# Fetching every 14th group's last tile of source rows row by row on SyncE in a graph network kernel

### What is the reference?

```python
msg  = relu(x[src] + edge_attr @ We.T + be)          # one row for each edge
aggr = segment_sum(msg, dst, num_segments=N)
h = (1.0 + eps) * x + aggr
h = relu(batchnorm(h @ W1.T + b1)) @ W2.T + b2
x = layernorm(x + relu(layernorm(h) + x))            # end of the first layer
y = segment_sum(take(x, src, axis=0) @ W, dst, num_segments=N) + x @ W_self
out = layernorm(x + y)
```

### What was edited?

In 13 of the 202 groups (25, 39, 53, ... 193) GpSimd gathers seven tiles and not eight. The 128 rows of the eighth tile come from SyncE: it loads the tile's 128 source numbers into `row_ix` (16 partitions of 8 numbers), loads eight of them at a time into its registers, and starts one DMA of one row (512 bytes) for each, at an address taken from the register. Ten rows are started in each step of SyncE's loop, over 13 steps, from 15 steps to 3 steps ahead of the group. The rows land in `fetched`, two buffers of 128 x 128, and VectorE adds the last tile from there in an instruction of its own. The values are loaded into registers with no run-time check of their range.

```diff
+ROW_TURN = 14
+ROW_FIRST = 25
+ROW_BATCH = 8
...
+        self.row_groups = list(range(ROW_FIRST, self.G - 1, ROW_TURN))
...
+    def gathered(self, g):
+        return J - (g in self.row_groups)
+    def landed(self, g):
+        return 16 * sum(self.gathered(i) for i in range(g % XB, g + 1, XB))
+    def row_steps(self):
+        per = -(-P // (ROW_TURN - 1))
+        rows, loads = {}, {}
+        for k, g in enumerate(self.row_groups):
+            at = g - 1 - ROW_TURN
+            loads[at - 2] = k
+            for i, a in enumerate(range(0, P, per)):
+                rows[at + i] = (k, a, min(P, a + per))
+        return rows, loads
...
+        fetched = [sb(f"fetched{b}", [P, D]) for b in range(2)]
+        row_ix = [sb(f"row_ix{b}", [P // ROW_BATCH, ROW_BATCH], I32) for b in range(2)]
...
+            def row_indices(k):
+                g = plan.row_groups[k]
+                if k >= 2:
+                    sp.wait_ge(s_row[k % 2], 16 * P * (k // 2))
+                sp.dma_start(row_ix[k % 2][:, :].unsqueeze(2),
+                             src[g * GE:(g + 1) * GE].rearrange("(i q j) -> i q j", q=ROW_BATCH, j=J)[:, :, J - 1:J],
+                             allow_slow_non_contiguous=True).then_inc(s_ix[k % 2], 16)
+            row_now = {}
+            def fetch_rows(k, a, b):
+                if a == 0:
+                    sp.wait_ge(s_ix[k % 2], ring(k, 2))
+                    if k >= 2:
+                        sp.wait_ge(s_pre, 2 * plan.row_groups[k - 2] + H)
+                for p in range(a, b):
+                    if p % ROW_BATCH == 0:
+                        i = p // ROW_BATCH
+                        _, row_now["at"] = nc.values_load_multi_w_load_instructions(
+                            row_ix[k % 2][i:i + 1, :], engines=[mybir.EngineType.SP], min_val=0, max_val=N - 1,
+                            skip_runtime_bounds_check_because="src holds node numbers, as the gathers of GpSimd take them")
+                    sp.dma_start(fetched[k % 2][p:p + 1, :],
+                                 xb_dram[bass.ds(row_now["at"][p % ROW_BATCH], 1), :]).then_inc(s_row[k % 2], 16)
...
                 for c in x_at.get(g, []):
                     load_x(c)
+                if g in row_loads:
+                    row_indices(row_loads[g])
+                if g in rows_at:
+                    fetch_rows(*rows_at[g])
                 for u in pieces_in.get(g, []):
                     load_piece(u)
...
-                gather(x if g < NX else xb_dram, src_all[:, place(g), :], xg[g % XB], s_xg[g % XB])
+                gather(x if g < NX else xb_dram, src_all[:, place(g), :], xg[g % XB], s_xg[g % XB],
+                       plan.gathered(g))
...
-                dve.wait_ge(s_xg[b], 16 * J * (g // XB + 1))
+                dve.wait_ge(s_xg[b], plan.landed(g))
...
-                    m = xg[b][:, h * JH:(h + 1) * JH, :]
-                    nc.vector.tensor_add(m, psM[h][:, :].rearrange("p (j d) -> p j d", j=JH), m).then_inc(s_pre, 1)
+                    part_M = psM[h][:, :].rearrange("p (j d) -> p j d", j=JH)
+                    if h and g in plan.row_groups:
+                        k = plan.row_groups.index(g)
+                        m = xg[b][:, JH:J - 1, :]
+                        nc.vector.tensor_add(m, part_M[:, 0:JH - 1, :], m)
+                        dve.wait_ge(s_row[k % 2], 16 * P * (k // 2 + 1))
+                        nc.vector.tensor_add(xg[b][:, J - 1, :], part_M[:, JH - 1, :], fetched[k % 2][:, :]).then_inc(s_pre, 1)
+                    else:
+                        m = xg[b][:, h * JH:(h + 1) * JH, :]
+                        nc.vector.tensor_add(m, part_M, m).then_inc(s_pre, 1)
```

More of the change, by code:

```diff
@@ L391, in program @@
         s_xg = [sem(f"s_xg{b}") for b in range(XB)]
+        s_ix = [sem(f"s_ix{b}") for b in range(2)]
+        s_row = [sem(f"s_row{b}") for b in range(2)]
         s_T = sem("s_T")
@@ L618, in load_slab @@
                              slab_rows(y_dram, s)).then_inc(t_y[max(0, s - EARLY + 1)], 16)
+            def row_indices(k):
[19 more added lines that the diff above has]
+                                 xb_dram[bass.ds(row_now["at"][p % ROW_BATCH], 1), :]).then_inc(s_row[k % 2], 16)
+            rows_at, row_loads = plan.row_steps()
             x_at = {}
@@ L714, in _, with gather @@
                       allow_small_or_imprecise_dtypes=True).then_inc(s_ioc, 1)
-            def gather(table, index, rows_, signal):
-                for j in range(J):
+            def gather(table, index, rows_, signal, tiles=J):
+                for j in range(tiles):
                     pool.indirect_dma_start(rows_[:, j, :], None, table,
```

### What did one profiled run look like?

The page is one execution under the profiler, slowest core; times in us unless marked ns, Lnnn a source line. Parts: engine busy times, 40 slices in busy tenths (PEclk is TensorE's granted clock), DMA queues, the critical chain, the costliest instruction groups (busy, mean ns, idle before and its releaser), DMA issues.

```text
span 2122.6 us, 39127 instructions
## 1 busy us (share of the span) xinstructions
PE 1721.6 (81%) x14357; PEld 1349.3 (64%) x14357; DVE 1261.1 (59%) x1969; ACT 959.2 (45%) x2107; POOL 1558.2 (73%) x1642
## 2 busy tenths in 40 slices
PE   5578777778877878889888888999888897878786
PEld 4466666666766666767666766666565666655554
DVE  6658776776776676786677777343233333333357
ACT  3256565555555555655555555333223222323323
POOL 7777777777777777777777777777777777777760
PEclk9689899999999999999999999999989999989988
DMA  7546566556655656666766757676657656756665
GB/s 229 173 133 210 177 185 188 165 187 192 205 171 175 185 174 209 203 197 209 213 196 196 237 185 220 203 212 198 200 149 205 194 171 178 181 156 169 181 162 139
DMA packets 382052, 398.81 MB, mean 188 GB/s; under 512 B 176830, under 2 KB 316090, under 8 KB 381218
## 3 DMA queue, kind: packets, MB, share of 16 engines
q1 hardware_dynamic: 313186, 208.47, 34.0%
q0 software_dynamic: 52544, 108.57, 19.4%
q10 hardware_dynamic: 16128, 79.21, 9.6%
HBM read 306.54 MB, written 89.55 MB: 187 GB/s over the span
## 4 chain that ended last, share of the span: by engine, by line
POOL 52%; issue 19%; PE 15%; DVE 12%; DMA 1%; DVEq 0%; ACT 0%; SPq 0%; ACTq 0%; POOLq 0%
POOL xg L718 51%; DVE lr L1200 4%; PE psD L1582 4%; PE psM L1459 3%; PE psC L1516 3%; DVE lr L1198 3%; PE psT L1449 2%; PE psC L1582 1%; DMA xg<-x_plus_be,src_all 1%; DVE acc L1214 1%; DVE hot L1025 1%; DVE parts_r L1059 1%; POOL lr L750 1%; DMA ea<-in_edge_attr 1%; PE psT L1480 1%
## 5 line engine op out<-in xcount | busy, mean ns | idle before, releaser
L718 POOL DMA_INDIRECT xg<-x_plus_be,src_all x1568 | 1493.5, 952 | 477.9 <-issue 476.7
L1459 PE MATMUL psM<-WeT,eaT 128*128 128x128 f32 x3232 | 488.1, 299 | 151.5 <-DVE xg L1180 147.3
L1459 PEld LDWEIGHTS psM<-WeT,eaT 128*128 128x128 f32 x3232 | 439.7, 210 | 188.2 <-issue 159.5
L1180 DVE TENSOR_TENSOR xg<-psM,xg 128x512 f32<-128x512 f32 x404 | 259.4, 683 | 362.8 <-DMA xg<-x_plus_be,src_all 362.1
L831 ACT CAST cb_r<-psC 128x392 f16<-128x392 f32 x784 | 356.9, 494 | 251.7 <-PE psC L1516 244.9
L1516 PE MATMUL psC<-lr 128*128 128x196 f16 x3136 | 367.9, 256 | 124.5 <-DVE lr L1200 122.3
L801 ACT COPY eaT<-psT 128x512 f32<-128x512 f32 x404 | 237.0, 587 | 335.5 <-PE psT L1449 329.9
L1516 PEld LDWEIGHTS psC<-lr 128*128 128x128 f16 x3136 | 277.2, 103 | 171.0 <-DVE lr L1200 160.0
L1200 DVE TENSOR_TENSOR lr<-psI,keyd 128x3136 f16<-128x3136 f16 x196 | 348.6, 1779 | 0.0
L812 ACT ACTIVATE xg<-xg 128x512 f32<-128x512 f32 x404 | 253.3, 636 | 155.9 <-DVE xg L1180 129.8
L1167 DVE TENSOR_TENSOR acc<-acc,psT 128x64 f32 x202 | 44.8, 222 | 428.8 <-PE psT L1480 423.9
(11 more groups left out here) (177 smaller groups left out, 838.5 us busy)
## 6 DMA issues: line engine op xcount, KB each, us to landing
ea<-in_edge_attr SPq DMA_DIRECT2D x202, 512.0 KB
counts<-cb_r ACTq DMA_DIRECT2D x98, 784.0 KB
pn<-counts SPq DMA_DIRECT2D x108, 512.0 KB
xg<-x_plus_be,src_all POOLq DMA_INDIRECT x1568
pn<-counts SPq DMA_DIRECT2D x72, 256.0 KB
pn<-in_x SPq DMA_DIRECT2D x2, 1536.0 KB, 13.6
x_plus_be<-pn SPq DMA_DIRECT2D x2, 1536.0 KB
pn<-counts SPq DMA_DIRECT2D x21, 128.0 KB
```

The lines of the kernel that those rows point to most:

```text
L718: pool.indirect_dma_start(rows_[:, j, :], None, table, bass.IndirectOffsetOnAxis(ap=index[:, j:j + 1], axis=0)).then_inc(signal, 16)
L1180: nc.vector.tensor_add(m, psM[h][:, :].rearrange("p (j d) -> p j d", j=JH), m).then_inc(s_pre, 1)
L1459: ins = nc.tensor.matmul(psM[h][:, j * D:(j + 1) * D], eaT[h][:, j, :], WeT[:, :], start=True, stop=True)
```

### What were the times without the change?

| | |
|---|---|
| time, median of 3 | 2126.01 us |
| profiled execution: time, span | 2124.34 us, 2122.6 us |
| TensorE busy | 1721.6 us (81%) |
| GpSimd (POOL) busy | 1558.2 us (73%) |
| VectorE (DVE) busy | 1261.1 us (59%) |
| ScalarE (ACT) busy | 959.2 us (45%) |
| chain that ended last | POOL 52%, issue 19%, PE 15%, DVE 12% |
| packets of SyncE's queue (q1), share of 16 DMA engines | 313186, 34.0% |

### What happened to the run time?

The kernel now needs 0.87% less time.

The kernel with the change took 2106.07 us (median of four runs, 2102.87 to 2111.32) against 2125.52 us before: a ratio of 0.9913, 95% interval 0.9892 to 0.9935, about 19 us faster. Timed again beside the kernel before in the experiments, it took 2105.27 against 2123.10 us, a ratio of 0.9916 (0.9902 to 0.9930).

The account below looks back on a forecast made before the run. GpSimd's gathers were taken to bound the kernel except in the table's stretch: 13 x 1.25 = 16.2 us saved, less 3.7 us lost there, leaves 12.5 us, with SyncE's row issue hidden. Predicted 2113.5 us, range 2108 to 2145 us.

Parts of the forecast that it names:

- GpSimd as the pace: Over most of the run GpSimd's gather queue sets the pace, 1.25 us a gather; 13 gathers fewer save 16.2 us.
- Three gathers lost in the table's stretch: From about 885 to 1380 us the table paces; savings in groups 95, 109 and 123 are lost, 3.7 us.
- the forecast's reading: In the table's stretch GpSimd only runs further ahead, so gathers saved there gain nothing.
- The range: Whole kernel: 2108 to 2145 us around 2113.5 us, with 12.5 us of gain left after the three lost gathers.
- SyncE's cost: On SyncE a row takes 0.6 us, ten take 6 us of a 10 us step, expected to stay hidden.
- VectorE's added instructions: On VectorE, 13 added instructions are short and stand where it waits for rows anyway; no time was charged.
- The way to a slower kernel: SyncE's rows cost 1.1 us each, steps take 12.5 us against 10, about 2540 us; chance of any slower result 0.26.

### Why the forecast named the right cause and too small a gain

**The main cause.** GpSimd's stream of gathers sets the end of this kernel, 1.25 us for each, and the change takes 13 of them away. With those 13 gathers left out and nothing put in their place the kernel took 2107.14 us against 2122.82, a ratio of 0.9926, and the change itself 0.9913 and 0.9916 in two sets of runs; their intervals overlap. With the 13 gathers left out, GpSimd's last gather began 16.2 us earlier. With the row fetches added and no gather taken away the ratio was 0.9999 (0.9990 to 1.0008). So the gain is that of the gathers, 13 x 1.25 = 16.2 us of some 18 to 19 measured, and the rows cost nothing that can be measured.

**GpSimd as the pace: right.** Before the change its busy share was 73%, below TensorE's 81%, but nearly all the rest of its time was issue, 491 us, 0.30 us for each gather, and it waited for other engines only 1.2 us in total at its gathers (us in total, times, longest):

```profile
POOL xg L718 <- issue: 490.9, 1611, 0.3
...
POOL xg L718 <- PE psT L1471: 1.2, 4, 0.3
```

The Trainium skill, in "Perfetto Trace Analysis", section "Identifying the Most-Contended Engine", advises to judge TensorE by MFU (the share of peak matmul work that it does) and by its share of weight loads, not by its busy matmuls, and to take the engine with the highest occupancy. By weight loads the trace agrees: they filled 64% of the span, so GpSimd with 73% is the most contended.

**Three gathers lost in the table's stretch: wrong.** This is the step that failed. The forecast saw that between 885 and 1380 us the chain that ended last runs over the table work of VectorE and TensorE. It said that GpSimd would only run further ahead there, concluded that this was lost, and took 3 x 1.25 = 3.7 us off the gain for the three gathers of groups 95, 109 and 123. GpSimd did run ahead, but nothing was lost. The chain tells which work was late, not whether GpSimd stood still. Before the change it waited for no other engine in that stretch; the only line of its waits there is its issue (us in total, times, longest):

```profile
POOL xg L718 <- issue: 120.1, 394, 0.3
```

It kept its 1.25 us and ran ahead of the segment sums within the ring of four buffers, where at its closest it still had about 11 us of room. A saving made there lengthens the head start, and once the table is done the kernel is back on GpSimd's pace and the head start counts in full. With eight gathers left out inside the stretch alone the kernel took 2113.66 us against 2122.82, 9.2 us off, where the forecast's reading gave none and full payment gave 10; the segment sums came 2.8 us earlier than before at group 120, inside the stretch, and 13 us earlier at group 148, behind it. The room is a limit: with 32 gathers left out there, 40 us of GpSimd's time, it gained 8.7 us, and GpSimd waited 36.3 us for the segment sums. The change uses less than that room; in its two profiles GpSimd came within 5.3 and 4.7 us of the limit.

**The range.** With 16.2 us in place of 12.5 the sum gives 2109.8 us; measured were 2106.07 us, below the forecast's range, which began at 2108. So the three gathers explain 3.7 of the 7.4 us between the forecast and the measured time, and 0.5 us is the kernel before, taken at 2126.01 and measured at 2125.52 us. The forecast set its lower end just under full payment of the gathers and left no room for the spread of the runs, which went from 2102.87 to 2111.32 us.

**What stays open.** The two sets of runs are 19.5 and 17.8 us below before, 3.3 and 1.6 us more than the gathers, and the intervals of both hold 0.9924, which 16.2 us would give. Two parts of the profiles differ. In the change's two profiles GpSimd's last gather begins 11.7 and 16.4 us earlier than before. In the first, that of the slowest run of its set, the median gather took 947 ns, where it took 944 ns in the second and before; 3 ns in each of 1603 gathers are 4.8 us, about what the first lacks. And the part behind the last gather is 1.2 and 2.7 us shorter than the 63.6 us before. With the gathers left out and no row fetched it took 62.6 us, and with the rows fetched and no gather taken away 61.4 us, so it moves by as much without the change. TensorE's mean granted clock in that part, as a share of full speed, was 0.86 before, 0.86 and 0.91 in the change's two profiles, and 0.85 where it took 61.4 us, so the clock alone does not set its length. Whether the change has any hand in the 1.6 to 3.3 us was not separated from the spread.

**SyncE's cost: right in size and in effect.** The forecast put a row at 0.6 us and expected it to stay hidden; SyncE's waits for TensorE fell from 1736 to 733 us, 0.60 us for each of 1664 rows. Ten rows take 5 to 6 us of a step of about 10 us, in time that SyncE had spent waiting. VectorE's additions from the fetched rows never waited for them. In the first profile TensorE waited 6.3 us, in five waits behind 1850 us, for pieces of the table that SyncE loads behind the rows; in the second it did not.

**VectorE's added instructions: small, as the forecast said.** The 13 additions take 0.28 us each, and the addition before each falls from 0.68 to 0.55 us, so about 1.8 us are added in all, in a run in which VectorE waits 337 us for other rows. The forecast placed all 13 where it waits for rows; in the table's stretch, where three of them stand, it waited only 8.8 us for rows before the change.

**The way to a slower kernel: real, but not at ten rows.** The forecast's rival was SyncE's loop becoming the longest step, at 1.1 us for a row; a row took 0.60 us, and ten of them did not make it so. With 22 rows in a step the kernel took 2497.31 us: SyncE held 61% of the chain, and TensorE waited 234.7 us for the edge attributes and 160.5 us for pieces of the table, which stand behind the rows in SyncE's order. That is one run, 374 us slower than the kernel before. Somewhere between ten and 22 rows in a step the cost begins; no run tried a number between them.

**What was traded.** GpSimd issued the 128 rows of a tile in 1.25 us; SyncE needs 128 x 0.60 = 77 us for the same rows. The change pays because those 77 us are spread over 13 steps in which SyncE spent much of the time waiting, and the 1.25 us lay on the path. The Trainium skill, in "DMA: Bandwidth & Descriptors", section "Issuing engines are not separate DMA queues", says that spreading DMAs over issuing engines saves only the time of the sequencer that starts them, usually small beside the transfer. The trace agrees on what is saved, GpSimd's time to start a gather. Beside the run that time was not small here: 1616 gathers at 1.25 us are 2020 of the 2122.6 us.

### What carries over to other kernels?

A stretch in which the chain runs over another engine doesn't make savings on the pacing engine worthless: look whether that engine waits there, and how long its next buffer has already been free. As long as there is room, the saving is kept as a head start and paid out later; the room is also its limit. A queue that mostly waits can take work that is sixty times dearer there (77 us against 1.25 us here), if its waits show the time step by step and if what stands behind it in program order isn't made late.

### What was unexpected of the hardware?

A load of eight numbers from SBUF into SyncE's registers took 0.79 us (median of 208), 0.10 us a number, and a one-row DMA at a register's address 0.23 us of issue (median of 1664), less than the 0.38 us of a plain store of a 128 x 512 block on the same queue. Fetching 1664 rows of 512 bytes beside all the gathers left GpSimd's spacing of 1.25 us as it was: the median gather took 944 ns with the rows and without.
